# Four stacked graph layers: per-partition scalars on VectorE, two low parts on GpSimd, new instruction orders and banks

### Which function is being tuned?

```python
# layer 0 (heads of 32), then LayerNorm
logits = q @ k.T / sqrt(32) + log(clip(adj, 1e-8));  out = softmax(logits) @ v
x = layer_norm(x + out @ Wo.T + bo)
# layers 1 and 3
fp = x @ W + b;  logits = (fp @ wq + bq) + (fp @ wk + bk).T + (1 - adj) * -1e9
x = softmax(leaky(logits)) @ fp + x
# layer 2 (heads of 32)
scores = Q @ K.T / sqrt(32) + (x @ wg1)[:, None] + (x @ wg2)[None, :] + bg + log(adj + 1e-9)
x = softmax(scores) @ V + x
```

### What was edited?

- Three VectorE steps change form. The maximum of layer 2 took two tensor_tensor steps and now takes two tensor_scalar operations with the soul column as a per-partition scalar. The bias of the layer norm (less) is made by one tensor_scalar per graph. The biases of q and k are both added to q's column alone, so the mask transposes wait for the projection (fp_ready) and not for the bias (qk_ready).
- The low parts of x for layers 2 and 3 (turn_x "2" and "3") are made by GpSimd instead of VectorE.
- ORDER, EARLY, LATE and FILLERS are new for all engines; the step at which an engine's round begins moves too. The banks of the other products come from a table (HOMES) instead of in turn.

```diff
 ORDER "tensor":
-        (0, "k", "0", 0), (1, "out_proj", "0", 0), (1, "out_proj", "0", 1), (0, "q", "0", 0), (2, "v", "2", 0),
-        (2, "k", "2", 0), (0, "scores", "A", 0), (3, "use", "B", 0), (3, "den", "B", 0), (2, "v", "2", 1),
-        (1, "turn_x", "1", 0), (0, "turn_max", "A", 0), (0, "again", "A", 0), (0, "shift", "A", 0), (1, "fc", "1", 0),
...
+        (4, "mask", "3", 0), (1, "wide", "A", 0), (3, "turn_max", "B", 0), (3, "again", "B", 0),
+        (3, "shift", "B", 0), (0, "k", "0", 0), (1, "out_proj", "0", 0), (0, "q", "0", 0), (1, "out_proj", "0", 1),
+        (2, "v", "2", 0), (0, "scores", "A", 0), (3, "den", "B", 0), (3, "use", "B", 0), (2, "k", "2", 0),
+        (1, "turn_x", "1", 0), (2, "v", "2", 1), (0, "turn_max", "A", 0), (0, "again", "A", 0), (0, "shift", "A", 0),
...
 ORDER "gpsimd":
-        (0, "turn_x", "0", 0), (0, "bias", "0", 0), (4, "den", "B", 0), (4, "bias", "3", 0), (1, "weigh", "A", 0),
-        (1, "den", "A", 0), (3, "weigh", "B", 0), (1, "penalty", "", 0), (1, "rstd", "", 0), (-1, "adj_t", "", 0)],
+        (2, "turn_x", "2", 0), (3, "weigh", "B", 0), (0, "adj_t", "", 0), (0, "penalty", "", 0), (1, "rstd", "", 0),
+        (-1, "turn_x", "0", 0), (3, "den", "B", 0), (0, "weigh", "A", 0), (3, "turn_x", "3", 0),
+        (-1, "bias", "0", 0), (3, "bias", "3", 0), (0, "den", "A", 0)],
...
-BANK = {key: OTHER_BANKS[OTHERS.index(key) % len(OTHER_BANKS)] if key in OTHERS else SCORE_BANKS[0] for key in LAG}
+BANK = {key: HOMES[key] if key in HOMES else SCORE_BANKS[0] for key in LAG}
...
-                    elif name == "turn_x" and where == "0":
...
+                    elif name == "turn_x":
+
+                        pool.wait_ge(xt_hi_ready[where], G.no + 1)
+                        x = x_t[:, :] if where == "0" else sum_t[where][:, G.odd if where == "2" else 0, :, :].rearrange(
+                            "p k n -> p (k n)")
+                        pool.tensor_tensor(xt_lo[where][:, :, :].rearrange("p k n -> p (k n)"), x,
+                                           xt_hi[where][:, :, :].rearrange("p k n -> p (k n)").bitcast(F32), ALU.subtract
+                                           ).then_inc(xt_ready[where], 1)
...
-                        a = soul[:, G.odd, :].unsqueeze(2).unsqueeze(1).broadcast_to([P, HALF, GROUP, 2])
-                        dve.tensor_tensor(top[:, :, :].rearrange("p r (g h) -> p r g h", g=GROUP), a,
-                                          least["B"][:, :, :].rearrange("p r (g h) -> p r g h", g=GROUP),
-                                          ALU.subtract).then_inc(topped, 1)
...
+                        for g in range(GROUP):
+                            dve.tensor_scalar(least_cols["B"][:, :, 2 * g:2 * g + 2], least["B"][:, :, 2 * g:2 * g + 2],
+                                              soul[:, G.odd, g:g + 1], soul[:, G.odd, g:g + 1],
+                                              ALU.subtract, ALU.add).then_inc(least_ready["B"], 1)
...
-                        dve.scalar_tensor_tensor(less[:, :], moments[:, :, 0], -1.0, rstd[:, :], ALU.mult, ALU.mult
-                                                 ).then_inc(centred, 1)
...
+                        for g in range(GROUP):
+                            dve.tensor_scalar(less[:, g:g + 1], moments[:, g, 0:1], rstd[:, g:g + 1], -1.0,
+                                              ALU.mult, ALU.mult).then_inc(centred, 1)
...
-                        qk = fp[where][:, :, DIM:WIDE]
-                        dve.tensor_tensor(qk, qk, qk_b[where][:, :].unsqueeze(1).broadcast_to([P, GROUP, 2]), ALU.add
+                        q = fp[where][:, :, DIM]
+                        dve.tensor_scalar(q, q, qk_b[where][:, 0:1], qk_b[where][:, 1:2], ALU.add, ALU.add
                                           ).then_inc(qk_ready[where], 1)
...
-                    pe.wait_ge(qk_ready[layer], G.no + 1)
+                    pe.wait_ge(fp_ready[layer], GROUP * (G.no + 1))
```

More of the change, by code:

```diff
@@ L27 @@
     "tensor": [
[7 rows of a table removed]
-    "vector": [
[6 rows of a table removed]
-        (0, "out_proj", "0", 0), (2, "weigh", "B", 2), (2, "weigh", "B", 3), (-1, "adj_t", "", 0),
-        (0, "out_proj", "0", 1), (3, "inv", "3", 0), (0, "norm", "", 0), (-1, "max", "A", 0), (-1, "max", "A", 1)],
-    "scalar": [
[8 rows of a table removed]
[8 rows of a table added]
+    "vector": [
+        (3, "weigh", "B", 3), (1, "out_proj", "0", 1), (4, "inv", "3", 0), (0, "max", "A", 0), (1, "norm", "", 0),
[7 rows of a table added]
+    "scalar": [
[8 rows of a table added]
     "gpsimd": [
-        (0, "turn_x", "0", 0), (0, "bias", "0", 0), (4, "den", "B", 0), (4, "bias", "3", 0), (1, "weigh", "A", 0),
-        (1, "den", "A", 0), (3, "weigh", "B", 0), (1, "penalty", "", 0), (1, "rstd", "", 0), (-1, "adj_t", "", 0)],
+        (2, "turn_x", "2", 0), (3, "weigh", "B", 0), (0, "adj_t", "", 0), (0, "penalty", "", 0), (1, "rstd", "", 0),
+        (-1, "turn_x", "0", 0), (3, "den", "B", 0), (0, "weigh", "A", 0), (3, "turn_x", "3", 0),
+        (-1, "bias", "0", 0), (3, "bias", "3", 0), (0, "den", "A", 0)],
     "sync": [
-        (-1, "load", "", 0), (4, "store", "", 0)],
+        (-1, "load", "", 0), (5, "store", "", 0)],
 }
@@ L99 @@
+        (0, "weigh", "A", 1), (0, "weigh", "A", 2), (0, "weigh", "A", 3), (0, "den", "A", 0), (1, "adj_t", "", 0),
         (0, "wide", "A", 0), (0, "split", "A", 0), (0, "out_proj", "0", 0), (0, "out_proj", "0", 1),
-        (0, "norm", "", 0), (1, "max", "A", 0), (1, "max", "A", 1), (1, "max", "A", 2), (1, "max", "A", 3),
-        (0, "turn_x", "1", 0), (1, "weigh", "A", 1), (0, "qk", "1", 0), (1, "weigh", "A", 2), (1, "weigh", "A", 3),
-        (0, "mask", "1", 0), (2, "adj_t", "", 0), (0, "leak", "1", 0), (1, "den", "A", 0), (0, "inv", "1", 0),
@@ L103 @@
-        (1, "wide", "A", 0), (1, "split", "A", 0), (0, "mix", "1", 0), (0, "turn_x", "2", 0), (1, "out_proj", "0", 0),
-        (1, "out_proj", "0", 1), (3, "adj_t", "", 0), (1, "norm", "", 0), (2, "max", "A", 0), (2, "max", "A", 1),
[2 rows of a table removed]
+        (1, "max", "A", 0), (0, "norm", "", 0), (1, "max", "A", 1), (1, "max", "A", 2), (1, "max", "A", 3),
+        (0, "turn_x", "1", 0), (1, "weigh", "A", 1), (1, "weigh", "A", 2), (0, "qk", "1", 0), (0, "mask", "1", 0),
+        (1, "weigh", "A", 3), (0, "leak", "1", 0), (0, "inv", "1", 0), (1, "den", "A", 0), (2, "adj_t", "", 0),
@@ L107 @@
+        (0, "mix", "1", 0), (1, "wide", "A", 0), (1, "split", "A", 0), (1, "out_proj", "0", 0),
+        (1, "out_proj", "0", 1), (2, "max", "A", 0), (1, "norm", "", 0), (2, "max", "A", 1), (2, "max", "A", 2),
+        (2, "max", "A", 3), (1, "turn_x", "1", 0), (2, "weigh", "A", 1), (2, "weigh", "A", 2), (1, "qk", "1", 0),
+        (1, "mask", "1", 0), (2, "weigh", "A", 3), (3, "adj_t", "", 0), (1, "leak", "1", 0), (2, "den", "A", 0),
         (1, "inv", "1", 0), (0, "max", "B", 0), (0, "max", "B", 1), (0, "max", "B", 2), (0, "max", "B", 3),
@@ L108 @@
         (0, "max_parts", "B", 0), (2, "wide", "A", 0), (1, "mix", "1", 0), (2, "split", "A", 0),
[1 row of a table removed]
-        (2, "out_proj", "0", 1), (0, "weigh", "B", 3), (2, "norm", "", 0), (3, "max", "A", 0), (3, "max", "A", 1),
[5 rows of a table removed]
-        (0, "leak", "3", 0), (4, "adj_t", "", 0), (2, "turn_x", "2", 0), (1, "weigh", "B", 1),
-        (3, "out_proj", "0", 0), (3, "out_proj", "0", 1), (1, "weigh", "B", 2), (1, "weigh", "B", 3),
-        (3, "norm", "", 0), (4, "max", "A", 0), (0, "inv", "3", 0), (4, "max", "A", 1), (4, "max", "A", 2),
[4 rows of a table removed]
@@ L123 @@
-        (2, "max_parts", "B", 0), (1, "mask", "3", 0), (4, "wide", "A", 0), (5, "adj_t", "", 0), (3, "mix", "1", 0),
-        (4, "split", "A", 0), (1, "leak", "3", 0), (3, "turn_x", "2", 0), (2, "weigh", "B", 1),
-        (4, "out_proj", "0", 0), (2, "weigh", "B", 2), (2, "weigh", "B", 3), (4, "out_proj", "0", 1),
-        (5, "max", "A", 0), (5, "max", "A", 1), (4, "norm", "", 0), (5, "max", "A", 2), (5, "max", "A", 3),
[5 rows of a table removed]
-        (5, "split", "A", 0), (2, "leak", "3", 0), (3, "weigh", "B", 1), (3, "weigh", "B", 2), (6, "adj_t", "", 0),
@@ L133 @@
-        (5, "out_proj", "0", 0), (3, "weigh", "B", 3), (2, "inv", "3", 0), (5, "out_proj", "0", 1),
-        (6, "max", "A", 0), (5, "norm", "", 0), (6, "max", "A", 1)],
[1 row of a table added]
+        (2, "out_proj", "0", 1), (3, "max", "A", 0), (2, "norm", "", 0), (3, "max", "A", 1), (3, "max", "A", 2),
[4 rows of a table added]
+        (2, "mix", "1", 0), (0, "mask", "3", 0), (4, "adj_t", "", 0), (3, "split", "A", 0), (0, "leak", "3", 0),
+        (1, "weigh", "B", 1), (3, "out_proj", "0", 0), (1, "weigh", "B", 2), (1, "weigh", "B", 3),
+        (3, "out_proj", "0", 1), (4, "max", "A", 0), (3, "norm", "", 0), (4, "max", "A", 1), (4, "max", "A", 2),
[6 rows of a table added]
@@ L135 @@
+        (2, "weigh", "B", 3), (4, "out_proj", "0", 1), (5, "max", "A", 0), (1, "inv", "3", 0), (4, "norm", "", 0),
[7 rows of a table added]
```

(92 more changed lines are left out.)

13 lines of the change are left out of this document (1 added, 12 removed), and 335 rows, old and new, of tables (EARLY, FILLERS, HOMES, LATE).

### Where does the old version spend its time?

The page is one execution under the profiler, slowest core; times in us unless marked ns, Lnnn a source line. Parts: engine busy times, 40 slices in busy tenths (PEclk is TensorE's granted clock), DMA queues, the critical chain, the costliest instruction groups (busy, mean ns, idle before and its releaser), DMA issues.

```text
span 1798.2 us, 68824 instructions
## 1 busy us (share of the span) xinstructions
PE 1757.7 (98%) x28155; PEld 1647.2 (92%) x28155; DVE 1475.6 (82%) x3361; ACT 1372.0 (76%) x3792; POOL 731.3 (41%) x797
## 2 busy tenths in 40 slices
PE   7999999999999999999999999999999999999997
PEld 6899999999999999999999999999999999999986
DVE  4688888888888888888888888888888888888875
ACT  3677787777787787787787787787787787787774
POOL 3343344343443343443443343343443443443421
PEclk8999999999999999999999999999999999999999
DMA  3101011011011011011011011011011011011100
GB/s 116 39 20 49 26 49 49 26 49 50 26 49 49 26 49 49 27 49 49 26 49 50 26 49 50 26 49 49 26 49 49 26 49 49 26 49 49 35 8 25
DMA packets 48261, 74.56 MB, mean 41 GB/s; under 512 B 5456, under 2 KB 21968, under 8 KB 47952
## 3 DMA queue, kind: packets, MB, share of 16 engines
q1 hardware_dynamic: 47376, 69.49, 12.1%
q10 hardware_dynamic: 576, 0.68, 0.1%
HBM read 53.37 MB, written 16.78 MB: 39 GB/s over the span
## 4 chain that ended last, share of the span: by engine, by line
PE 87%; ACT 3%; DMA 3%; DVE 3%; issue 2%; POOL 2%; SPq 0%; DVEq 0%; POOLq 0%; ACTq 0%
PE banks L1111 15%; PE banks L1176 14%; PE banks L1113 13%; PE banks L1112 13%; PE banks L1325 7%; PE banks L1220 6%; PE banks L1211 6%; DMA x_t<-x_t_dram 3%; PE banks L1199 2%; PE banks L1285 2%; PE banks L1225 2%; PE banks L1313 1%; PE banks L1319 1%; POOL weights_B L684 1%; PE banks L1279 1%
## 5 line engine op out<-in xcount | busy, mean ns | idle before, releaser
L684 POOL TENSOR_TENSOR weights_B<-weights_B,adj 128x512 f32<-128x512 f32 x64 | 113.0, 1766 | 299.1 <-ACT weights_B L765 299.1
L690 POOL TENSOR_TENSOR inv_parts_A<-inv_both_A,own 128x512 fp32r<-128x512 f32 x64 | 66.7, 1042 | 303.7 <-DVE inv_both_A L1035 303.7
L1000 DVE TENSOR_REDUCE least_cols_A<-banks 128x4 f32<-128x512 f32 x256 | 159.4, 684 | 33.8 <-PE banks L1176 33.7
L1000 DVE TENSOR_REDUCE least_B<-banks 128x4 f32<-128x512 f32 x256 | 172.6, 681 | 11.6 <-PE banks L1185 11.5
L1111 PE MATMUL banks<-w_hi_v,xt_hi 128*128 128x258 f32 (+1 forms) x512 | 157.3, 307 | 9.5 <-DVE pick L883 9.5
L1111 PE MATMUL banks<-w_hi_f,xt_hi 128*128 128x258 f32 x512 | 162.3, 317 | 2.3 <-DVE xt_lo L875 0.7
L839 ACT ACTIVATE fp<-banks 128x258 f32<-128x258 f32 x256 | 92.6, 390 | 89.1 <-PE banks L1113 89.1
L765 ACT ACTIVATE banks<-banks,v_B 128x256 f32<-128x256 f32 x384 | 153.4, 474 | 0.0
L1111 PE MATMUL banks<-xt_hi,w_hi_k 128*128 128x256 f32 x512 | 150.7, 294 | 0.3 <-DVE xt_lo L875 0.3
L1113 PE MATMUL banks<-w_lo_v,xt_hi 128*128 128x258 f32 (+1 forms) x512 | 145.1, 283 | 0.0
L1112 PE MATMUL banks<-w_hi_v,xt_lo 128*128 128x258 f32 (+1 forms) x512 | 145.0, 283 | 0.0
(11 more groups left out here) (192 smaller groups left out, 6172.0 us busy)
## 6 DMA issues: line engine op xcount, KB each, us to landing
x_t<-x_t_dram SPq DMA_DIRECT2D x64, 256.0 KB, 3.6
x_in<-x_dram SPq DMA_DIRECT2D x64, 256.0 KB, 3.6
out_dram<-x_out SPq DMA_DIRECT2D x64, 256.0 KB, 2.4
adj_t<-adj_t_dram SPq DMA_DIRECT2D x64, 128.0 KB, 3.4
adj<-adj_dram SPq DMA_DIRECT2D x64, 128.0 KB, 2.0
scratch<-weights_dram SPq DMA_DIRECT2D x9, 256.0 KB, 6.6
scratch<-weights_dram ACTq DMA_DIRECT2D x2, 256.0 KB, 4.3
out_bias<-L_gnn_bo_dram ACTq DMA_DIRECT2D x1, 128.0 KB, 7.8
```

The lines of the kernel that those rows point to most:

```text
L684: pool.tensor_tensor(units, units, weight_of[where][:, G.four, :, :].unsqueeze(2).broadcast_to([P, GROUP, 2, P]), ALU.mult).then_inc(first ...
L1000: dve.tensor_reduce(to, bank[SCORE_BANKS[n]].rearrange("p (u m) -> p u m", u=UNITS), axis=AX.X, op=ALU.min).then_inc(maxed[where], 1)
```

### How fast was the old version?

| | us |
|---|---|
| median of 3 runs | 1796.31 (1795.67 to 1799.39) |
| span of the profiled execution | 1798.2 |
| TensorE matmuls busy | 1757.7 (98%) |
| VectorE busy | 1475.6 (82%) |
| ScalarE busy | 1372.0 (76%) |
| GpSimd busy | 731.3 (41%) |

### What did the forecast say?

The prediction took TensorE to bound the kernel. From 1796.3 us it subtracted 4 us for waits before the transposes of x and 3 us for the early and late orders, giving 1789, stated as 1790 us, range 1780 to 1801.

### What happened to the run time?

Faster: a run takes 0.93% less time than it did.

| | before, us | after, us |
|---|---|---|
| median | 1797.37 (4 runs) | 1780.37 (1780.0 to 1781.95, 4 runs) |
| profiled execution (span) | 1798.2 | 1778.2 |
| TensorE matmuls busy | 1757.7 | 1751.3 |
| VectorE busy | 1475.6 | 1447.8 |
| ScalarE busy | 1372.0 | 1391.5 |

The kernel after is faster by 17.0 us. The ratio is 0.9907, with a 95% interval of 0.9893 to 0.9921.

The account below looks back on a forecast made before the run.

Parts of the forecast that it names:

- the waits of the middle: TensorE's transposes of x waiting for ScalarE's norm, 9.0 us in all; half of these to go, about 4 us.
- the ends: TensorE idle 10.1 us of first 20 and 6.4 of last 18; new early and late orders give 3 us.
- At most 0.6% of the middle, about 10 us: TensorE's matmuls cover 397.6 of 400 us, so at most about 10 us over 1,600 us can come back.
- At about the 1.28 us that the first layer's takes there: Two low parts moved to GpSimd take about 1.28 us each, some 2.6 us more per group there.
- Most of the time saved on VectorE is saved off the path: Two low parts, 701 ns each, leave VectorE; most time saved there is off the path, as TensorE bounds.
- The rival: Each group waits 0.2 us (rstd behind more GpSimd work), 13 us more, about 1805 us; slower by over 0.2%: chance 0.17.

### Why was the prediction right or wrong?

The direction was right and the size was not: I forecast 1790 us, 6.3 us less than 1796.3, and the kernel took 1780.37 us, 17.0 us less than the 1797.37 us of the runs beside it. The time lies at the lower edge of the range of 1780 to 1801 us. The forecast was too small in both of its terms, the waits of the middle and the ends.

**The main cause.** Two things of about the same size made the gain: loads that no longer come late, and a better start. Between the two profiled executions, which lie 20.0 us apart, the middle gave 12.3 us, the first 150 us gave 8.7, and the end cost 0.9, whose cause is open.

In the middle of the kernel before, 11 of 57 rounds lasted 27 to 28.5 us and most others 26.80; in the kernel after all last 26.76. Nine of the 11 long rounds came from a load. SyncE issued the load of x_t behind the load of adj, which waited for GpSimd's penalty step, and behind a store. ScalarE wanted x_t 3.9 us after the issue; it landed after 3.6 us in the median, but after up to 6.0 us in some rounds. The norm stood behind ScalarE's step, and TensorE's transposes behind the norm. With the loads alone reordered in the kernel before, the waits for x_t went away, the longest round fell to 27.14 us, and the middle shrank by 8.2 us (1792.5 us against 1798.2 in the medians). The other 4.1 us of the middle are not isolated.

For the start, two runs that both have the new operations, one with the old start orders and banks and one with the new, at nearly equal clocks (0.76 and 0.74 of the full clock between 20 and 40 us) differ by 6.7 us at the fifth group. Of the 8.7 us between the two kernels 6.0 were gained after 46 to 49 us, at the full clock; the rest fits an earlier return of the full clock, which no run separates from the change.

The page of the kernel before already had a sign of the load. These are the engines' shares of the chain of work that ended last, in the kernel before and in the kernel after:

```profile
PE 87%; ACT 3%; DMA 3%; DVE 3%; issue 2%; POOL 2%; SPq 0%; DVEq 0%; POOLq 0%; ACTq 0%
...
PE 96%; DVE 2%; ACT 1%; issue 1%; DMA 0%; POOL 0%; SPq 0%; DVEq 0%; ACTq 0%; POOLq 0%
```

The page puts the 3% of DMA in the first line down to the load of x_t, and they are gone in the second.

**What the new operations do.** By themselves they are no gain: with the new operations alone in the old orders the kernel took 1807.5 us, 10 us more than before. The new small forms take longer on VectorE (287 ns for the bias of q, where the old form took 159), and in the old orders TensorE's scores and transposes of layer 2 start 0.15 us after the VectorE steps behind them: the ordinary round grew by 0.10 us at the one and 0.15 at the other. But the new orders do not work without them: with the old operations in the new orders it took 1866.6 us, 86 us more than the kernel after, and with only the three small steps in their old forms 1820.4 us, 40 us more. The new order puts GpSimd's first-layer low part right behind rstd, and the old form of the norm's bias, which reads two SBUF tensors, then lasts until that GpSimd operation ends: 1103 ns in the mean instead of 206 for each of the two new ones. With the small steps in their old forms the round grew by 0.61 us, 0.43 of it behind this bias and 0.18 behind the old bias of q and k, for which the mask transposes waited again. So new operations and new orders belong together; each without the other is slower than the kernel before. The order of the loads is a gain by itself.

**Point by point.**

- "At most 0.6% of the middle, about 10 us" could come back. This bound came from TensorE's idle time in the windows, 2.4 of 400 us, and the middle gave 12.3 us. The busy time hides short waits, since a matmul's record is longer than the distance to the next (0.28 us against 0.12 us in the projections), and so covers part of the gap behind it. The starts of one step from round to round show them all.
- "I expect half of these waits to go, about 4 us." This is the step that failed most. I saw that the transposes waited for ScalarE's norm, 9.0 us in all, and took the chain of the norm (projection, statistics, rstd, bias) for the cause, whose slack the new order changed only from 0.5 to 1.1 us. In the groups that waited, the bias was ready long before: in the round of group 23 at 662.96 us, and the norm began at 666.07. What ended last was the load of x_t in front of the norm on ScalarE. I had not asked what released the step before the norm. In the middle all of the waits went, not half, and no term of the sum stood for the loads.
- "I give the new early and late orders 3 us." They gave 8.7 at the start and took 0.9 at the end, so this term was less than half of what it measured. It was a guess with no row behind it, and of the 8.7 us about 2 may be the clock (an estimate from 0.57 and 0.66 of the full clock over 20 us).
- "At about the 1.28 us that the first layer's takes there" was right: 1291 ns. It was also right that this costs nothing in the new order.
- "Most of the time saved on VectorE is saved off the path" holds for the kernel after, where VectorE's busy time fell by 27.8 us and the view of waits lists none of TensorE's in the middle. But I treated the operations as mere durations. What they also change is whom they wait for and how late the steps behind them end: with the old operations in the new orders the kernel took 86 us more.
- The rival, that each group waits 0.2 us because rstd stands behind more GpSimd work and the transposes closer to the projection, did not come about: the slack is 1.1 us. Its sum does not come out either: 13 us on 1796.3 are 1809 us, or 1806 less the 3 us of the ends, and not 1805. Its near relative showed when the three small VectorE steps had their old forms in the kernel after: the bias waited for GpSimd and the round grew by 0.61 us.

### What carries over to other kernels?

When an engine waits for a step, look at what released the step before that one on the same engine; an in-order engine passes a late load on to everything behind it. Issue a load as soon as its buffer is free, and not behind another load or store in the queue that waits for something later. Before VectorE and GpSimd work close together on a critical chain, look at which VectorE operations read two SBUF tensors: a tiny one can last as long as the GpSimd operation beside it. Where an engine waits on another in every round, a step that grows by 0.1 us on the other is paid in every round. And measure rounds by the starts of one step, not by the busy share of an engine.

### What did the hardware show that I had not expected?

A VectorE operation that reads two SBUF tensors ended within 0.02 us of the GpSimd operation that had begun before it, in two traces, that of the kernel after with all operations in their old forms and places, and that with the three small steps alone in their old forms: 1.23 and 1.19 us for an operation of 0.16 us. It is not only those with two: VectorE's copy of adj, from one SBUF tensor to another, took 700 and 696 ns in these two runs, for 284 ns in the kernel before, where no GpSimd operation ran as it began. It goes the other way too: GpSimd's weighing of layer 2, which overlapped VectorE's low part in the kernel before, took 1766 ns, and 1292 ns in the kernel after. With per-partition scalars the bias was not held up, since both halves ended within 0.33 us beside a running GpSimd operation. But the scalars have a price of their own: a tensor_scalar on one element per partition took 153 ns with constants and 206 ns with one per-partition scalar, and those with two took 282 to 287 ns on two or eight elements, against 159 to 180 ns for the tensor_tensor forms that they replace.

A load of 256 KB landed 3.6 us after its issue in the median, and up to 6.0 us in the middle, when it was the third of five issued within 2 us, and 2.7 us when it stood alone. And TensorE's clock in the start differs from execution to execution: between 20 and 40 us it was 0.57, 0.66 or 0.74 to 0.76 of its full value, and two kernels with the same start (the kernel after, and the same with the load of x_t held back from group 7 on) reached the first transposes 2.4 us apart (46.00 and 43.65 us).
